# Attention scores from three bf16 parts in 64 stack rows a head, in place of rounded float32 parts in 32 rows

## The diff under test

- A head's stack has 64 bf16 columns instead of 32 float32 ones: six slots of 8 for three parts of q (and of k), three slots for minus the maximum, seven for the patch of the token. Slots that hold the same part are written by one copy (`put`).
- Two heads, not four, go into one transpose, so a tile's stacks take eight bf16 transposes and fill a bank with 1024 bf16 values a partition.
- A score product works on 64 rows of bf16. Its count is the same.
- The corner mask of attention 2 (last key of tile 0 against first query of tile 1) comes from a product of the identity with one mask column for each of the four heads of a bank, in the units of unequal tiles; before, it was a code in the stack.

Core of the diff (left out: counts of semaphore steps, buffers and casts of the new types, constants, and the order of heads in `largest`, `values` and `finish`):

```diff
@@ stack layout
-ST = 32
-CH = P // ST
-SHIFT = slice(3 * HD, 3 * HD + 2)
-CODE = 5
-MASKED = slice(3 * HD + 2, 3 * HD + 2 + CODE)
+ST = 64
+MASKED = slice(51, 58)
+SPLIT_Q = (slice(0, 3), slice(3, 6, 2), slice(4, 5))
+SPLIT_K = (slice(2, 5), slice(1, 6, 4), slice(0, 1))
@@ Attention.vector, split
-            qs, ks = (slots(c[:, :, :, 0:3 * HD]) for c in (net.qs_rounded[:, b], net.ks_rounded))
-            chain(v.tensor_copy(qs[:, :, 0:2, :], q.unsqueeze(2).to_broadcast(twice)))
-            chain.then_wait(v.tensor_copy(ks[:, :, 0:3:2, :], k.unsqueeze(2).to_broadcast(twice)))
+            rests = [heads(net.rest[:, i]) for i in range(2)]
+            qs, ks = (slots(c[:, :, :, 0:6 * HD]) for c in (net.qs[:, b], net.ks))
+            def put(part, i, src):
+                at = (SPLIT_Q, SPLIT_K)[i][part]
+                dst = (qs, ks)[i][:, :, at, :]
+                return v.tensor_copy(dst, src.unsqueeze(2).to_broadcast([P, TPB * H, dst.shape[2], HD]))
+            chain(put(0, 0, q))
+            chain.then_wait(put(0, 1, k))
+            chain(v.tensor_tensor(rests[0], q, qs[:, :, 0, :], ALU.subtract))
+            chain.then_wait(v.tensor_tensor(rests[1], k, ks[:, :, 2, :], ALU.subtract))
             between()
-            v.memset(net.qs[:, b, :, :, SHIFT].rearrange("p t h s -> p (t h) s"), 0.0)
-            v.tensor_tensor(qs[:, :, 2, :], q, qs[:, :, 0, :], ALU.subtract)
-            v.tensor_tensor(ks[:, :, 1, :], k, ks[:, :, 0, :], ALU.subtract).then_inc(self.stacks.sem, 1)
+            v.memset(net.qs[:, b, :, :, 48:51], 0.0)
+            chain(put(1, 0, rests[0]))
+            chain.then_wait(put(1, 1, rests[1]))
+            v.tensor_tensor(qs[:, :, 4, :], rests[0], qs[:, :, 3, :], ALU.subtract)
+            v.tensor_tensor(ks[:, :, 0, :], rests[1], ks[:, :, 1, :], ALU.subtract).then_inc(self.stacks.sem, 1)
@@ Attention.vector, maximum
-            high, low = (net.qs_rounded[:, b, :, :, SHIFT.start + i] for i in range(2))
-            chain.then_wait(v.tensor_copy(high, net.mneg[:, :, :]))
-            v.tensor_tensor(low, net.mneg[:, :, :], high, ALU.subtract).then_inc(self.mparts.sem, 1)
+            mrow = [net.qs[:, b, :, :, 48 + i] for i in range(3)]
+            chain.then_wait(v.tensor_copy(mrow[0], net.mneg[:, :, :]))
+            chain.then_wait(v.tensor_tensor(net.mrest[:, :, :], net.mneg[:, :, :], mrow[0], ALU.subtract))
+            chain.then_wait(v.tensor_copy(mrow[1], net.mrest[:, :, :]))
+            chain.then_wait(v.tensor_tensor(net.mrest[:, :, :], net.mrest[:, :, :], mrow[1], ALU.subtract))
+            v.tensor_copy(mrow[2], net.mrest[:, :, :]).then_inc(self.mparts.sem, 1)
@@ Attention.scalar, stacked and shifted_queries
-                nc.scalar.copy(dst.rearrange("p j t -> p (j t)"), net.bank[4 + g % 2]).then_inc(self.qkT.sem, 1)
+                nc.scalar.copy(dst.rearrange("p j t -> p (j t)"), net.bankb[4 + g % 2]).then_inc(self.qkT.sem, 1)
...
-                nc.scalar.copy(net.qTm[:, tt].rearrange("p j t -> p (j t)"), net.bank[6 + tt]
+                nc.scalar.copy(net.qTm[:, tt].rearrange("p j t -> p (j t)"), net.bankb[6 + tt]
@@ Attention.tensor, score
-            for r in range(2 if mask is not None else 0):
-                mm(net.scores[:, slot, r, :], net.identb[:, :], mask.unsqueeze(1).to_broadcast([P, CH, P]), start=True,
-                   stop=False, skip_group_check=True)
-            for c in range(CH):
+            for r in range(2 if mask else 0):
+                bank = net.scores[:, slot, r, :]
+                cols, m = mask
+                out = bank.rearrange("p (j k) -> p j k", j=4)[:, :, cols]
+                mm(out, net.identb[:, :], m.unsqueeze(1).to_broadcast([P, 4, m.shape[1]]), start=True, stop=False,
+                   skip_group_check=True)
+            for jj in range(4):
                 for r in range(2):
-                    rows = slice(ST * (2 * u + r), ST * (2 * u + r + 1))
-                    ins = mm(net.scores[:, slot, r, c * P:(c + 1) * P], left[rows, c, :], right[rows, c, :],
-                             start=mask is None, stop=(mask is None or c == CH - 1), skip_group_check=True)
+                    rows = slice(64 * r, 64 * r + 64)
+                    ins = mm(net.scores[:, slot, r, jj * P:(jj + 1) * P], left[rows, 4 * u + jj, :],
+                             right[rows, 4 * u + jj, :], start=not mask, stop=(not mask or jj == 3),
+                             skip_group_check=True)
@@ Attention.tensor, turn_stack
-            for j in range(H // CH):
+            for j in range(H // 2):
                 ins = nc.tensor.transpose(bank[:, j * P:(j + 1) * P],
-                                          src[:, CH * j:CH * (j + 1), :].rearrange("p h s -> p (h s)"), net.ident[:, :])
+                                          src[:, 2 * j:2 * j + 2, :].rearrange("p h s -> p (h s)"), net.identb[:, :])
@@ build: masks of the second attention (a pair of tiles apart, a pair of the same tile)
-                      mask=net.causal[:, 0, :], maskT=net.causal[:, 1, :])
+                      mask=((slice(P - 1, P), net.causal[:, 0, P - 1:P]), (slice(0, P), net.causal[:, 1, :])),
+                      maskT=((slice(0, 1), net.causal[:, 2, 0:1]), (slice(0, P), net.causal[:, 3, :])))
```

More of the change, by code:

```diff
@@ L76, in __init__ @@
         self.best = self.sb("best8", [ROWS, 8])
-        self.hid, self.hid_rounded = self.sb_twice("hidden", [P, 2, 2 * FT, P])
+        self.hid = self.sb("hidden", [P, 2, 2 * FT, P])
         self.sil = self.sb("silu_gate", [P, 2, 4 * P])
@@ L1534, in __init__ @@
         self.biased = Tally(net, "attn_biased", 1)
-        self.front_steps = Tally(net, "attn_front_steps", 11 if rel else 2)
-        self.max_steps = Tally(net, "attn_max_steps", 5 if rel else 3)
+        self.front_steps = Tally(net, "attn_front_steps", 15 if rel else 6)
+        self.max_steps = Tally(net, "attn_max_steps", 8 if rel else 6)
         self.back_steps = Tally(net, "attn_back_steps", 9 if rel else 5)
@@ L1576, in vector @@
         if self.rel:
-            corner_mask(net, dve)
+            v.memset(net.qs[:, :, :, :, MASKED].rearrange("p b t h s -> p (b t h) s"), 0.0)
         self.spread.wait(dve, 0)
@@ L1606, in split @@
             q, k = heads(net.qk[:, 0]), heads(net.qk[:, 1])
-            qs, ks = (slots(c[:, :, :, 0:3 * HD]) for c in (net.qs_rounded[:, b], net.ks_rounded))
-            twice = [P, TPB * H, 2, HD]
-            chain(v.tensor_copy(qs[:, :, 0:2, :], q.unsqueeze(2).to_broadcast(twice)))
-            chain.then_wait(v.tensor_copy(ks[:, :, 0:3:2, :], k.unsqueeze(2).to_broadcast(twice)))
-            between()
-            v.memset(net.qs[:, b, :, :, SHIFT].rearrange("p t h s -> p (t h) s"), 0.0)
-            v.tensor_tensor(qs[:, :, 2, :], q, qs[:, :, 0, :], ALU.subtract)
-            v.tensor_tensor(ks[:, :, 1, :], k, ks[:, :, 0, :], ALU.subtract).then_inc(self.stacks.sem, 1)
+            rests = [heads(net.rest[:, i]) for i in range(2)]
[8 more added lines that the diff above has]
+            chain.then_wait(v.tensor_tensor(rests[1], k, ks[:, :, 2, :], ALU.subtract))
+            between()
+            v.memset(net.qs[:, b, :, :, 48:51], 0.0)
[3 more added lines that the diff above has]
+            v.tensor_tensor(ks[:, :, 0, :], rests[1], ks[:, :, 1, :], ALU.subtract).then_inc(self.stacks.sem, 1)
             then()
@@ L1649, in largest @@
             dve.wait_ge(self.a_scored.sem, self.a_scored.at(n, a + 1))
-            out = net.mx[:, int(kt != qt), qt, :].rearrange("p (c r) -> p r c", r=CH)[:, 2 * u:2 * u + 2, :]
-            v.reduce_max(out, net.scores[:, 0].rearrange("p r (c k) -> p r c k", c=CH), AX.X).then_inc(self.amax.sem, 1)
+            out = net.mx[:, int(kt != qt), qt, :].rearrange("p (j r) -> p r j", r=2)[:, :, 4 * u:4 * u + 4]
+            v.reduce_max(out, net.scores[:, 0].rearrange("p r (j k) -> p r j k", j=4), AX.X).then_inc(self.amax.sem, 1)
         def maximum(n, b, chain):
@@ L1676, in finish @@
             dve.wait_ge(self.pv_tokens.sem, self.pv_tokens.at(n, qt + 1))
-            pv = net.bank[6 + qt].rearrange("p (r c s) -> p c r s", r=CH, s=VS)
+            pv = net.bank[6 + qt].rearrange("p (h s) -> p h s", s=VS)
             den = net.den[:, qt, :]
-            chain.then_wait(v.tensor_tensor(den.rearrange("p (c r) -> p c r", r=CH), pv[:, :, :, HD],
-                                            net.spsum[:, qt, :].rearrange("p (c r) -> p c r", r=CH), ALU.add))
+            chain.then_wait(v.tensor_tensor(den, pv[:, :, HD], net.spsum[:, qt, :], ALU.add))
             chain.then_wait(v.reciprocal(den, den))
-            heads = lambda rows: rows.rearrange("p (c r d) -> p c r d", r=CH, d=HD)
-            o = heads(net.att[:, qt, :])
-            src = pv[:, :, :, 0:HD]
+            o = net.att[:, qt, :].rearrange("p (h d) -> p h d", d=HD)
+            src = pv[:, :, 0:HD]
             if self.rel:
-                chain.then_wait(v.tensor_tensor(o, src, heads(net.prod2[:, qt, 0, :]), ALU.add))
```

(71 more changed lines are left out.)

## The program it belongs to

```python
# attention 1: patches of 20 tokens, every second token (two patches in each block of 40)
dots = jnp.einsum('brhsd,brhtd->brhst', q, k) * scale
attn = jax.nn.softmax(dots, axis=-1)
out = jnp.einsum('brhst,brhtd->brhsd', attn, v)
...
# attention 2: causal over the 256 tokens of a batch, with relative positions clipped at 2
scores = jnp.einsum('bhqd,bhkd->bhqk', Qh, Kh)
scores = (scores + jnp.einsum('bhqd,qkd->bhqk', Qh, rel_k)) / scale
scores = jnp.where(causal[None, None], scores, jnp.asarray(-1000000000.0, scores.dtype))
attn = jax.nn.softmax(scores, axis=-1)
out = jnp.einsum('bhqk,bhkd->bhqd', attn, Vh) + jnp.einsum('bhqk,qkd->bhqd', attn, rel_v)
```

## Where the time went without the edit

| what | value |
|---|---|
| time, median of 3 runs | 1024.12 us (1018.19 to 1024.28) |
| profiled execution, its own time | 1023.4 us |
| span of its profile | 1021.6 us |
| busy: PE, DVE, ACT, POOL | 951.7, 633.2, 429.2, 308.3 us |
| first and last product of the scores (L1926) | 160.2 and 822.3 us |
| attention 2, residual add (L1696) of two batches in a row starts at | 661.13 and 685.47 us |
| score products (L1926), median | 271 ns, x1280 |
| transposes of stacks (L1952), mean | 284 ns, x384 |

### Profiler output for the unedited kernel

The page is one execution under the profiler, slowest core; times in us unless marked ns, Lnnn a source line. Parts: engine busy times, 40 slices in busy tenths (PEclk is TensorE's granted clock), DMA queues, the critical chain, the costliest instruction groups (busy, mean ns, idle before and its releaser), DMA issues.

```text
span 1021.6 us, 21498 instructions
## 1 busy us (share of the span) xinstructions
PE 951.7 (93%) x7851; PEld 735.2 (72%) x7851; DVE 633.2 (62%) x1852; ACT 429.2 (42%) x839; POOL 308.3 (30%) x391
## 2 busy tenths in 40 slices
PE   6999988999989999899999988999999988999996
PEld 3788855777758788688888844666666457888885
DVE  6676546778667877764444368777776258544444
ACT  1333314777634246324554402444444323355552
POOL 5572002004226157007665302000000010466631
PEclk9999997999999999799999999999999699999999
DMA  7900000000000000001111020000000010011114
GB/s 236 283 2 1 2 1 1 1 2 2 2 1 2 2 21 12 11 3 48 44 45 38 22 73 1 1 2 2 1 2 2 1 42 2 26 45 45 46 27 124
DMA packets 27731, 31.23 MB, mean 31 GB/s; under 512 B 5999, under 2 KB 20214, under 8 KB 27632
## 3 DMA queue, kind: packets, MB, share of 16 engines
q1 hardware_dynamic: 22640, 20.55, 6.6%
q0 software_dynamic: 4992, 9.32, 3.5%
HBM read 22.51 MB, written 8.26 MB: 30 GB/s over the span
## 4 chain that ended last, share of the span: by engine, by line
PE 75%; DVE 16%; issue 3%; ACT 3%; POOL 1%; DMA 1%; SPq 0%; DVEq 0%; POOLq 0%; ACTq 0%
PE banks0to L1926 9%; PE bank L1442 9%; PE banks0to L1402 5%; PE banks0to L841 5%; PE banks0to L1403 5%; PE banks0to L1404 4%; PE bank L1428 4%; PE bank L2000 4%; PE banks0to L849 4%; PE bank L119 3%; PE bank L1952 3%; PE bank L860 3%; PE banks0to L1921 3%; PE bank L1940 2%; DVE expert_sum L578 2%
## 5 line engine op out<-in xcount | busy, mean ns | idle before, releaser
L1110 DVE TENSOR_TENSOR hidden<-silu_gate,banks0to 128x512 f32<-128x512 f32 x110 | 75.5, 687 | 142.7 <-PE banks0to L1404 141.0
L1859 ACT ACTIVATE normed_T<-banks0to 128x1024 f32<-128x1024 f32 x80 | 81.9, 1023 | 102.5 <-PE banks0to L1926 102.0
L1651 DVE TENSOR_REDUCE score_max<-banks0to 128x8 f32<-128x1024 f32 x80 | 98.0, 1225 | 41.5 <-PE banks0to L1926 37.2
L1331 ACT COPY hidden<-bank 128x512 f32<-128x512 f32 x110 | 64.6, 587 | 132.7 <-PE bank L1428 132.7
L1442 PE MATMUL bank<-l_w,hidden 128*128 (+1 forms) x880 | 117.6, 277 | 2.7 <-ACT hidden L1331 2.7
L1442 PEld LDWEIGHTS bank<-l_w,hidden 128*128 128x128 f32 x880 | 109.6, 193 | 13.1 <-ACT hidden L1331 3.6
L1293 POOL DMA_INDIRECT stacks_and_choice<-l_ffn_normed,v_tokens x78 | 75.6, 969 | 110.2 <-DVE v_tokens L1280 86.2
L1305 POOL DMA_INDIRECT l_ffn_results<-normed_T,v_tokens x78 | 78.3, 1004 | 73.8 <-DVE normed_T L1131 43.2
L204 POOL TENSOR_TENSOR ln_rstd<-ln_var_eps,minus_half 128x4 f32<-128x4 f32 x24 | 25.4, 1060 | 237.3 <-DVE ln_var_eps L197 237.3
L578 DVE SCALAR_TENSOR_TENSOR expert_sum<-bank,gate,expert_sum 128x128 f32<-128x128 f32 x224 | 63.0, 343 | 49.2 <-PE bank L860 47.5
L119 PE MATMUL bank<-ident_bf 128*128 128x512 bf16 (+1 forms) x290 | 81.1, 402 | 8.9 <-issue 5.0
(11 more groups left out here) (289 smaller groups left out, 1903.8 us busy)
## 6 DMA issues: line engine op xcount, KB each, us to landing
l_w<-in_L_ffn_w_e SPq DMA_DIRECT2D x2, 2048.0 KB, 13.3
stacks_and_choice<-l_ffn_results SPq DMA_DIRECT2D x8, 512.0 KB, 5.4
l_w<-in_L_ffn_w SPq DMA_DIRECT2D x1, 2048.0 KB, 10.2
l_ffn_normed<-stacks_and_choice SPq DMA_DIRECT2D x7, 256.0 KB, 2.3
stacks_and_choice<-l_ffn_normed,v_tokens POOLq DMA_INDIRECT x78, 2.6
l_ffn_results<-normed_T,v_tokens POOLq DMA_INDIRECT x78, 2.3
x_tokens<-in_L_attn_x SPq DMA_DIRECT2D x4, 256.0 KB, 4.0
out_x<-x_tokens SPq DMA_DIRECT2D x4, 256.0 KB, 2.3
```

Source lines behind the costliest of these rows:

```text
L1651: v.reduce_max(out, net.scores[:, 0].rearrange("p r (c k) -> p r c k", c=CH), AX.X).then_inc(self.amax.sem, 1)
L1859: nc.scalar.activation(net.pT[:, i % 2, :, :], net.scores[:, 1], ACT.Exp).then_inc(self.exps.sem, 1)
```

## Expected

The prediction took TensorE to bound attention 1, with its work traded for ScalarE's and VectorE's. Losses of 7 us (attention 1), 4 (attention 2) and 3 (fronts) made 14 on 1024: 1038 us, range 1019 to 1056.

## Timing with the edit

The edit cost 1.9% of the run time.

| | before | after |
|---|---|---|
| median of the timed runs | 1024.2 us | 1042.66 us (1039.57 to 1049.77) |
| ratio, 95% interval | | 1.0188 (1.014 to 1.0236) |
| profiled execution, its own time / span | 1023.4 / 1021.6 us | 1040.49 / 1038.6 us |
| batch of attention 1, residual add to residual add | 14.37 us | 16.07 us |
| batch of attention 2 | 24.34 us | 25.67 us |

What follows compares the result with a forecast made beforehand.

Steps and rivals of the forecast that it cites:

- Six longer copies stand in a row before the key scores: Attention 1, last values to key scores: ScalarE's longer copies in a row make 7.0 us from 4.67, 2.3 us more.
- The rest of the batch, 9.7 us, loses 1.1 us: Attention 1 outside the copy stretch: cheaper score products save 1.1 us, at best 1.8; net batch 0.5 to 1.2 us slower.
- VectorE, 79% busy, limits attention 2: 0 to 1 us a batch slower: Attention 2: VectorE goes from 19.2 to 21.7 us of a 24.3 us batch, limiting gains; 4 us slower in all.
- Longer fronts add 3 us: Fronts of both attention stages get longer, with no other work to hide them: 3 us more.
- If eight products take 0.25 us and the copies are hidden, 1008 us: Opposite case: TensorE regains 2.4 us a batch in attention 1, 3.7 in attention 2; over 1% faster given 0.15.

## Looking back

### Why the prediction held, and which of its steps did not

The prediction was 1038 us (1019 to 1056), slower; the kernel takes 1042.66 us, 1.0188 (1.014 to 1.0236) of before. The main cause of the loss, by runs: TensorE's saving is real but could not be had, because the third bf16 part lengthens VectorE's split (the copies and subtractions that lay the parts of q and k into the stacks), and copies of 1024 values lengthen ScalarE's row ahead of the key scores. With the third part left out the changed kernel took 1019.57 us (0.9886 of before), with the copies made over 512 words 1028.65 us (1.0052), with both 998.0 us (0.9672). The split is the larger part: by the medians 23 us against 14, and 45 with both away.

- "Six longer copies stand in a row before the key scores": right in mechanism. The stretch from last values to key scores went from 4.7 to 6.3 us (222.62 to 228.92), not to 7.0: copies in a row start 0.92 us apart, not 1.02. With the copies over 512 words the batch of attention 1 fell from 16.07 to 15.10 us. The Trainium skill (ScalarE: Activation LUTs, Step-by-step: what each stage is for) gives 0.833 ns an element for float32 and bf16 alike. Here 512 more took 1027 less 587 = 440 ns, 0.86 an element, close to it. So a copy pays for elements and not for bytes: the same bytes read as 512 words started 0.49 us apart.
- "The rest of the batch, 9.7 us, loses 1.1 us": this step failed. It stayed at 9.8 us, though products were cheaper than I had them (eight in 0.33 us, not 0.43, for which no row stood). I had counted only ScalarE's work as a limit in attention 1. The first half of VectorE's split, ahead of the third maximum, took 0.76 us before (224.09 to 224.85) and 1.86 us after (232.98 to 234.84), and TensorE then stood 0.89 us waiting for that maximum. Net 1.70 us a batch in place of 0.5 to 1.2. That the whole stage still came to 7.6 us by its adds, near the 7 that I had summed, is luck: its last two batches, with less work of later batches in them, gave 1.8 us back, which I had not counted.
- "VectorE, 79% busy, limits attention 2: 0 to 1 us a batch slower": 1.33 us measured, 6.9 over the five batches from the first add on, where I had 4 for all. That VectorE binds is right, its size too small: a busy share doesn't tell that the extra work lies ahead of the maximum that frees a bank. Leaving out the third part brought 1.85 us a batch there. The stretch with ScalarE's copies is on the chain there as well: 6.3 us from the end of the values to the first mask products of the key scores (696.00 to 702.33).
- "Longer fronts add 3 us": the first residual adds come 5.5 and another 4.0 us later. In attention 1 both causes stand behind it: the add at 198.00 us came at 195.47 with the third part left out, at 193.24 with short copies, and at 188.85 with both. The miss was covered in the sum by something that I had not foreseen: the last two batches of attention 2 took 38.29 us in place of 46.44, with the clock at 0.96 in place of 0.82. The kernel before, with four more VectorE operations in its split, ran them at 1.00 in 39.03 us, so some 7.4 us of it is the clock; without that the loss would have been near 24 us and not 17 (an estimate: 17.0 and 7.4). So the total came out near for partly wrong reasons.
- "If eight products take 0.25 us and the copies are hidden, 1008 us": eight take 0.33 us. It took removing both other costs to have that saving, 998.0 us.

Not tested alone: the three further steps of the maximum, and the corner masks. In the changed kernel's attention 1 the steps of the maximum are off the chain, beside ScalarE's row; with both causes away they stand on it.

### What to carry to other kernels

Before trading work of the busiest engine for work of others, follow one batch: an engine that works in order delays whatever stands behind the new work, here a maximum that frees a PSUM bank behind a split that grew from 0.76 to 1.86 us, however low its busy share is. Price a PSUM copy by its elements (1.03 us for 1024 bf16 values, 0.59 for 512 float32 words of the same bytes), and see whether two bf16 values can be moved as one word; whether every bit pattern survives that, no run here shows. The granted clock can cost more than the wait itself (a batch took 23.73 us where at full clock it would take some 16.5, an estimate), so compare batches at the same granted clock.

### What was unexpected of the hardware

Six ScalarE copies more a batch, put into the kernel before, cost 9.4 us a batch in attention 1 (14.37 to 23.73 us), with the granted clock at 0.64, between its two levels of 1.2 and 2.4 GHz on average. Six products of 512 columns, which do nothing but keep TensorE at work, brought it to 17.14 us at 1.00. The Trainium skill (TensorE: Matmul & The Clock Gate, What's actually happening) says that activity is what releases the throttle. These two runs agree.

Three other measurements show that a batch's mean activity doesn't tell when the clock falls. In the changed kernel TensorE stood still 3.3 us of each 16.07 us batch of attention 1 and stayed at 1.00, where with the six extra copies it stood still 1.7 us of 23.73. With four more VectorE operations in the split of the kernel before, one batch of attention 2 ran at 1.00 in 25.55 us and the next at 0.73 in 32.07 us on the same instructions. And in the kernel before the clock was 0.82 over two batches in which TensorE was busy 95% of the time; seen closer, it went to 0.50 right behind a stretch (798.54 to 801.74 us) in which TensorE had worked 1.71 of 3.2 us. What decides is open.

Copying pairs of bf16 values as float32 words brought the distance between ScalarE's copies from 0.92 to 0.49 us, and eight score products on 64 bf16 rows took 0.33 us where eight on 32 float32 rows took 0.59.
